# Poolings of a three-level graph U-Net: eight search rounds on one joined key, and the skip sums of the full graph cut into two, two and three column blocks

## What was changed

It does four things. The tanh is computed with its numerator and denominator interleaved and its end cases prepared on the side. The search takes eight rounds: four on the high key, then the low key is joined to it (high key minus its found border, times 65536, plus low key) and searched in four more rounds without the extra totals; kept nodes are written straight from the last border, and the tie test is read after that. Ranks, row numbers and picks take fewer VectorE steps, the picks come in two halves, and the node rows are stored in two parts. The skip sums of the full graph, formerly 3, 1 and 3 column blocks, are now 2, 2 and 3; those of the middle level, formerly 4 in the third search, are 3 there and 1 ahead of the first up convolution.

```diff
-        SKIP_PASSES = ((0, 0, 3, 0), (0, 3, 4, 7), (0, 4, BLOCKS, 0), (1, 0, 4, 0))
-        SKIP_OUT = (3, 4, 8, 12)
+        SKIP_PASSES = ((0, 0, 2, 0), (0, 2, 4, 6), (0, 4, BLOCKS, 0), (1, 0, 3, 0), (1, 3, 4, 3))
+        SKIP_OUT = (2, 4, 8, 11, 12)
...
-        RAW_ROUND = 2
+        LATE_SKIP_AT, LATE_SKIP = 5, 18
+        NODE_STORES = (((0, 12, 3), (12, TILES, L_RAW[0])), ((0, LEVEL_TILES[1], L_RAW[1]),))
...
-                    sp.dma_start(to, node_rows[lv]).then_inc(nodes_stored, DMA)
+                    for t0, t1, groups in NODE_STORES[lv]:
+                        sp.wait_ge(node_rows_out, before(L_RAW, lv) + groups)
+                        sp.dma_start(to[:, t0:t1, :], node_rows[lv][:, t0:t1, :]).then_inc(nodes_stored, DMA)
...
 tanh:
+                squared_at = mark(v.tensor_tensor(x2, x, x, ALU.mult))
+                mark(v.tensor_scalar(high, x, TANH_CLAMP, 1.0 - BELOW_1, ALU.is_ge, ALU.mult))
+                dve.wait_ge(dve_step, squared_at)
+                p_at = mark(v.tensor_scalar(p, x2, TANH_P[0], None, ALU.mult))
+                q_at = mark(v.tensor_scalar(to, x2, TANH_Q[0], None, ALU.mult))
+                for k, c in enumerate(TANH_P[1:-1]):
+                    dve.wait_ge(dve_step, p_at)
+                    p_at = mark(v.scalar_tensor_tensor(p, p, c, x2, ALU.add, ALU.mult))
+                    dve.wait_ge(dve_step, q_at)
+                    if k < 2:
+                        q_at = mark(v.scalar_tensor_tensor(to, to, TANH_Q[1 + k], x2, ALU.add, ALU.mult))
...
-                        step(v.tensor_scalar(base, base, -float(sum(WHOLE_STEPS)), None, ALU.add))
-                        step(v.tensor_scalar(above, key, base, 0.0, ALU.is_gt, ALU.add, accum_out=search[:, 16:17]))
-                        total(v.tensor_scalar(equal, key, base, 0.0, ALU.is_equal, ALU.add, accum_out=search[:, 17:18]))
-                        step(v.tensor_tensor(chosen, chosen, above, ALU.add))
-                        step(v.tensor_tensor(need, need, psum[:, 7, 0:1], ALU.subtract))
...
-                    narrow(key_hi, WHOLE_STEPS, step, total)
-                    narrow(key_lo, WHOLE_STEPS, step, total)
-                    v.tensor_tensor(tie[:], psum[:, 7, 1:2], need, ALU.is_gt).then_inc(tie_ready, 1)
+                    for n, size in enumerate(WHOLE_STEPS):
+                        look(key, base, n)
...
+                    step(v.scalar_tensor_tensor(wide_base, count, 65536.0, wide_base, ALU.mult, ALU.add))
+                    step(v.scalar_tensor_tensor(both, wide, wide_base, key_lo, ALU.subtract, ALU.add))
+                    for n, size in enumerate(WHOLE_STEPS):
+                        look(both, low_base, n)
+                        if n == 0:
+                            v.memset(exact, 0.0).then_inc(keys_ready, 1)
+                        more_lows(2)
+                        reached()
+                        step(v.scalar_tensor_tensor(low_base, count, float(size), low_base, ALU.mult, ALU.add))
+                    v.tensor_scalar(kept16[:, 0:tiles_here], both, low_base, -offset, ALU.subtract, ALU.is_ge).then_inc(kept_ready, 1)
+                    step(v.tensor_scalar(search[:, 32:32 + FAN], psum[:, 7, 0:FAN], need, 0.0, ALU.is_equal, ALU.add, accum_out=exact))
+                    v.tensor_scalar(tie[:], exact, 1.0, None, ALU.is_lt).then_inc(tie_ready, 1)
...
+                    for t0, t1 in pick_parts(level):
+                        v.tensor_tensor(picks[:, t0:t1], iota_lo[:].rearrange("p (o n) i -> p o n i", o=1).broadcast_to((P, t1 - t0, P, 2)),
+                                        slots_of[:, 1, 2 * t0:2 * t1].rearrange("p (t o i) -> p t o i", o=1, i=2).broadcast_to((P, t1 - t0, P, 2)),
+                                        ALU.is_equal).then_inc(picks_ready, 1)
...
 TensorE:
-            SKIP_AHEAD = (30, 40, 32)
-            SKIP_ROUNDS = ((36, 41, 46, 51, 56, 61, 66, 71, 78, 87), (46, 52, 58, 64, 70, 76, 82, 88, 94, 100), (38, 44, 50, 56, 62, 68, 74, 80, 86, 92))
+            SKIP_AHEAD = (30, 22, 20)
+            SKIP_ROUNDS = ((36, 41, 46, 51, 56, 57, 62, 67), (28, 34, 40, 46, 52, 58, 64, 70), (26, 32, 38, 44, 50, 56, 62, 68))
+            SKIP_PICK = ((70, 72, 77, 86), (73, 75, 78, 86))
+            RAW_AT = {1: (0,), 3: (1,), 4: (2,), 5: (3, 4), 6: (5,), 7: (6,)}
...
-                if below == 0:
-                    skip_sums(0, 99, skip_sizes(0))
-                else:
-                    skip_sums(2, 112, skip_sizes(2))
+                skip_sums(skips, SKIP_PICK[below][3], skip_sizes(skips))
...
+                        elif i == LATE_SKIP_AT:
+                            skip_sums(4, 0, LATE_SKIP)
...
-                        if below > 0:
-                            skip_sums(skips, done, 112 if below == 1 else skip_sizes(3))
+                        if below == PACKINGS:
+                            skip_sums(skips, done, skip_sizes(3))
+                            pe.wait_ge(skip_out, SKIP_OUT[3])
+                        else:
+                            skip_sums(skips, done, SKIP_PICK[below][0])
```

More of the change, by code:

```diff
@@ L106 @@
 TURN_BANKS = 3
+NODE_MIDDLE = 1562.0
 ROW = (PAD, 13 * P, 7 * P, 4 * P)
@@ L846, in _ @@
                     else:
-                        pool.wait_ge(nodes_stored, DMA * (lv + 1))
+                        pool.wait_ge(nodes_stored, DMA * before([len(stores) for stores in NODE_STORES], lv + 1))
                         for m in range(tiles_up):
@@ L925, in step, with mark @@
                 dve.wait_ge(dve_step, steps[0])
+            def mark(ins):
+                ins.then_inc(dve_step, 1)
+                steps[0] += 1
+                return steps[0]
             def rsqrt(to, of, half):
@@ L1649, in pick @@
                     x, p, x2, th = (tiny[:, k, 0:tiles_here] for k in range(5, 9))
+                    high, low, inverse, wide, both = (tiny[:, k, 0:tiles_here] for k in range(5))
                     at = search_at[level]
@@ L1653, in pick @@
                     equal, key, above, chosen = (r34(at + k * tiles_here, tiles_here) for k in range(4))
+                    base, need, count, low_base, wide_base, exact = (search[:, k:k + 1] for k in (0, 1, 2, 3, 12, 13))
+                    key_hi, key_lo = (node_rows[level][:, :, P + k] for k in range(2))
+                    mark(v.memset(base, 1.0))
+                    mark(v.memset(low_base, 1.0))
+                    mark(v.memset(need, float(LEVEL_NODES[level + 1])))
+                    if level == 0:
+                        mark(v.tensor_copy(node_rows[0][:, :, P + 3], dcol[:, 0, 0, :]))
+                        mark(v.tensor_copy(node_rows[0][:, :, P + 2], keys[:, 6, :]))
+                    elif level == 1:
+                        mark(v.tensor_copy(node_rows[1][:, :, P + 5], dcol[:, 1, 0, 0:tiles_here]))
+                        mark(v.tensor_copy(node_rows[1][:, :, P + 2:P + 5], packed_keys[:, :, 0:3]))
                     if level == 0:
@@ L1662, in pick @@
                         step(v.tensor_scalar(x, node_rows[level][:, :, P], pool_norm[:, level:level + 1], None, ALU.mult))
-                    tanh(th, x, p, x2)
-                    step(v.tensor_scalar(th, th, 0.0, None, ALU.add))
+                    tanh(th, x, p, x2, high, low, inverse)
                     sign, bits = p.bitcast(I32), th.bitcast(I32)
-                    key_hi, key_lo = (node_rows[level][:, :, P + k] for k in range(2))
+                    low_bits = x2.bitcast(I32)
                     step(v.tensor_scalar(sign, bits, 31, 0x7FFFFFFF, ALU.arith_shift_right, ALU.bitwise_and))
@@ L1705, in pick @@
-                    lows = [LOWS_FIRST]
[L1707 to L1712, removed]
+                    shifted = mark(v.tensor_scalar(sign, bits, 16, None, ALU.arith_shift_right))
+                    low_at = mark(v.tensor_scalar(low_bits, bits, 0xFFFF, None, ALU.bitwise_and))
+                    dve.wait_ge(dve_step, shifted)
@@ L1714, in more_lows @@
+                    key_at = mark(v.scalar_tensor_tensor(key, sign, 32769.0, kept, ALU.add, ALU.mult))
+                    dve.wait_ge(dve_step, low_at)
+                    key_lo_at = mark(v.tensor_scalar(key_lo, low_bits, 1.0, None, ALU.add))
+                    dve.wait_ge(dve_step, key_at)
+                    offset = float(sum(WHOLE_STEPS))
+                    lows = [LOWS_FIRST]
                     def more_lows(n):
@@ new lines, in reached @@
+                    def reached():
+                        dve.wait_ge(totals_out, totals[0])
+                        step(v.tensor_scalar(search[:, 48:48 + FAN], psum[:, 7, 0:FAN], need, 0.0, ALU.is_ge, ALU.add, accum_out=count))
+                    for n, size in enumerate(WHOLE_STEPS):
+                        look(key, base, n)
+                        if n == 0:
+                            mark(v.tensor_scalar(wide, key, offset, 65536.0, ALU.add, ALU.mult))
+                            mark(v.tensor_copy(key_hi, key))
+                            more_lows(1)
```

(78 more changed lines are left out.)

180 lines of the change are left out of this document (84 added, 96 removed).

## The computation

```python
def topk_pool(x, w, src, dst, mask, k):
    score = jnp.tanh((x * w).sum(-1) / jnp.sqrt((w * w).sum()))
    _, idx = jax.lax.top_k(score, k)
    ...
    return (x[idx], new_id[src], new_id[dst], mask2, idx)
...
x = gcn_conv(x, in_W, in_b, src, dst, mask, n)
for i in range(DEPTH):                      # DEPTH = 3
    x = gcn_conv(x, dn_W[i], dn_b[i], src, dst, mask, n)
    x = jax.nn.relu(bn_train(x, dn_g[i], dn_beta[i]))
    xs.append(x)
    k = int(RATIO * n)
    x2, src2, dst2, mask2, idx = topk_pool(x, pool_w[i], src, dst, mask, k)
    stack.append((src, dst, mask, idx, n))
    x, src, dst, mask, n = (x2, src2, dst2, mask2, k)
x = jax.nn.relu(gcn_conv(x, bot_W, bot_b, src, dst, mask, n))
for i in range(DEPTH):
    psrc, pdst, pmask, idx, pn = stack[DEPTH - 1 - i]
    xf = jnp.zeros((pn, x.shape[1]), x.dtype).at[idx].set(x)
    src, dst, mask, n = (psrc, pdst, pmask, pn)
    x = jnp.concatenate([xf, xs[DEPTH - 1 - i]], axis=1)
    x = gcn_conv(x, up_W[i], up_b[i], src, dst, mask, n)
    x = jax.nn.relu(bn_train(x, up_g[i], up_beta[i]))
return gcn_conv(x, out_W, out_b, src, dst, mask, n)
```

## Where the time went without the edit

| | us |
|---|---|
| median of 3 runs | 1093.03 (1090.64 to 1096.88) |
| span of the profiled execution | 1086.4 |
| TensorE matmul busy | 919.9 (85%) |
| VectorE busy | 611.1 (56%) |
| ScalarE busy | 404.8 (37%) |
| GpSimd busy | 69.5 (6%) |
| chain that ended last: TensorE / VectorE / ScalarE / DMA / issue | 58% / 27% / 5% / 3% / 3% |

### Profiler output for the unedited kernel

One profiled execution on the slowest core, in us unless ns is written; L12 is line 12 of the kernel. 1 busy time (PEld: TensorE's weight loads), 2 busy tenths in 40 slices (PEclk: granted clock), 3 DMA queues, 4 the chain that ended last, 5 costly groups with the idle time before them and its releaser, 6 DMA issues.

```text
span 1086.4 us, 17543 instructions
## 1 busy us (share of the span) xinstructions
PE 919.9 (85%) x7173; PEld 610.7 (56%) x7173; DVE 611.1 (56%) x1611; ACT 404.8 (37%) x897; POOL 69.5 (6%) x91
## 2 busy tenths in 40 slices
PE   2368999999999999999999887958875776778997
PEld 1256667866655567755755554654434444455655
DVE  5889999977749725542202672644623644535222
ACT  0879999963650102740100312652104401221200
POOL 4000000000000000000000005030033100020000
PEclk9979999999999999999999998989986797889999
DMA  5010000009800020030000026732123100141002
GB/s 161 1 28 2 2 2 1 2 13 398 347 2 1 1 60 2 1 121 1 1 1 1 1 61 232 207 94 104 33 62 92 50 2 0 31 181 63 3 1 61
DMA packets 39455, 65.84 MB, mean 61 GB/s; under 512 B 3605, under 2 KB 27390, under 8 KB 38853
## 3 DMA queue, kind: packets, MB, share of 16 engines
q1 hardware_dynamic: 34302, 45.14, 12.2%
q0 software_dynamic: 4176, 17.86, 5.2%
q10 hardware_dynamic: 886, 1.61, 0.5%
HBM read 28.29 MB, written 36.31 MB: 59 GB/s over the span
## 4 chain that ended last, share of the span: by engine, by line
PE 58%; DVE 27%; ACT 5%; another core or an unknown queue 3%; DMA 3%; issue 3%; POOL 0%; DVEq 0%; ACTq 0%; SPq 0%; POOLq 0%
PE psum L3004 25%; DVE region L1054 7%; PE psum L2525 6%; DVE region L1047 6%; PE psum L2413 6%; PE psum L2754 2%; PE psum L2490 2%; PE psum L2318 2%; PE psum L2951 2%; PE psum L2822 2%; DVE region L1643 2%; PE psum L2343 1%; PE psum L2831 1%; PE psum L2986 1%
## 5 line engine op out<-in xcount | busy, mean ns | idle before, releaser
L3004 PE MATMUL psum<-adj,region 128*128 128x448 fp8e4 (+1 forms) x1200 | 202.6, 329 | 0.1
L3004 PEld LDWEIGHTS psum<-adj,region 128*128 128x128 f16 x1200 | 116.6, 98 | 79.8 <-DVE region L1836 0.5
L2343 PE MATMUL psum<-region 128*128 128x200 bf16 (+2 forms) x1176 | 113.4, 232 | 25.1 <-DVE region L1054 16.8
L2343 PEld LDWEIGHTS psum<-region 128*128 128x128 bf16 x1176 | 94.8, 100 | 59.8 <-DVE region L1054 31.2
L2144 ACT ACTIVATE region<-psum 128x512 fp8e4<-128x512 f32 (+6 forms) x111 | 62.0, 597 | 85.3 <-PE psum L2986 24.6
L3004 PE MATMUL psum<-region 128*128 128x448 fp8e4 (+3 forms) x452 | 82.4, 343 | 12.1 <-DVE region L1836 12.1
L1986 ACT ACTIVATE adj<-psum 128x400 fp8e4<-128x400 f32 x196 | 86.7, 521 | 14.6 <-PE psum L2347 14.0
L2318 PE MATMUL psum<-adj,region 128*128 128x448 fp8e4 x350 | 92.1, 356 | 0.0
L1054 DVE TENSOR_TENSOR region<-iota_key,region 128x1200 bf16<-128x1200 bf16 x147 | 91.2, 673 | 0.0
L1643 DVE CAST region<-psum 128x512 fp8e4<-128x512 f32 (+2 forms) x87 | 47.7, 599 | 77.2 <-remote 29.5
L1047 DVE TENSOR_TENSOR region<-iota_lo,region 128x3072 bf16<-128x3072 bf16 x49 | 85.6, 1747 | 4.7 <-PE psum L2347 4.6
(11 more groups left out here) (375 smaller groups left out, 1278.7 us busy)
## 6 DMA issues: line engine op xcount, KB each, us to landing
both_table<-adj SPq DMA_DIRECT2D x1, 10000.0 KB, 28.7
adj_table<-adj SPq DMA_DIRECT2D x1, 10000.0 KB, 54.7
region<-dk_dram SPq DMA_DIRECT2D x2, 1568.0 KB, 6.2
adj_table<-region SPq DMA_DIRECT2D x1, 2704.0 KB, 9.3
half_table<-region SPq DMA_DIRECT2D x2, 832.0 KB, 5.3
both_table<-region SPq DMA_DIRECT2D x1, 1650.0 KB, 9.3
xs_dram<-nodebuf SPq DMA_DIRECT2D x1, 1600.0 KB, 5.2
nodebuf<-xs_dram SPq DMA_DIRECT2D x1, 1600.0 KB
```

Source lines behind the costliest of these rows:

```text
L2343: pe.matmul(psum[:, q % BUILD_BANKS, i * KEYS + k0:i * KEYS + k1], hot_lo[:, r, c, j, :, i], hot_key[:, r, c, j, k0:k1, i], start=(n == 0) ...
L3004: last = pe.matmul(psum[:, b if b < BLOCKS else LAST_BANK, 0:width], here[:, t, k, :], rows, start=(t == 0 and k == 0), stop=(t == n_src - ...
```

## Timing with the edit

| | before | after |
|---|---|---|
| median of 4 runs, us | 1091.84 (1089.96 to 1096.88) | 1067.27 (1064.55 to 1067.45) |
| span of the profiled execution, us | 1086.4 | 1065.6 |
| matmul / VectorE / ScalarE / GpSimd busy, us | 919.9 / 611.1 / 404.8 / 69.5 | 908.7 / 597.1 / 404.2 / 69.5 |

What follows compares the result with a forecast made beforehand. In the poolings a serial VectorE chain with short TensorE totals, then gathers, set the time. Savings of 9, 9 and 6.5 us make 24.5, less 2.5 for moved TensorE work: 22 us, so 1071 us, range 1064 to 1080.

Steps and rivals of the forecast that it cites:

- First pooling, 9 us to the first gather: First pooling, tanh to first gather: shorter tanh and keys, search, ranks and picks together save 9 us.
- 3 us for the tanh: First pooling, tanh and key steps: interleaved, with copies and clears moved out, 7.0 us become 4, so 3 us saved.
- 4.8 for a search without its two extra totals: First pooling, search and choice: 22.95 us become 18.2, eight rounds of 2.2 us and two steps, so 4.8 us saved.
- 1.5 for ranks and picks: First pooling, kept flags to first gather, 8.5 us: shorter ranks and halved picks save 1.5 us.
- The store of the node rows in two parts: First pooling: second part, about half as large and issued earlier, is expected not to hold the first gather.
- Second pooling, 9 us: Second pooling: same steps on narrower tiles, and skip sums queued ahead of its ranks are lost; 9 us saved.
- Third pooling, 6.5 us: Third pooling: no ranks, and the rest of its skip sums comes before its degrees; 6.5 us saved.
- Moved TensorE work, charged at 2.5 us: Gather waits of first and second pooling: moved skip sums, 9.6 and 7 us, mostly hide; 2.5 us charged, late block included.
- later rows are still arriving and the turns catch up: First pooling, second gather wait: 50 more products, 9.6 us, make the start slip by 8 us, but turns catch up.
- The late block, counted as a cost: The late block of 26 skip-sum products: counted as a cost within the 2.5 us charged for moved TensorE work.

## Review

### Why the prediction was right in its total, and where its terms were off

**The main cause.** The kernel is 24.6 us faster (1091.84 to 1067.27) because the serial chain of small VectorE steps and TensorE totals in each of the three poolings is shorter: 3.4, 3.3 and 3.2 us out of tanh and keys, and 5.1, 4.8 and 8.2 us out of the searches, 28.0 in all by the traces. The searches still have eight rounds; they lost their two extra totals and the steps around them. With two rounds added to each search, and with products for TensorE in them, the changed kernel took 1078.18 us, 10.9 more than without them, and the three searches were 10.1 us longer. With the old tanh alone put back it took 1074.54, 8.1 more by the ratios; in its trace the tanh and keys are 5.2 us longer and the searches behind them 4.0. So steps of the tanh and of the search lie on the path that sets the end. The extra totals were not put back by themselves.

**First pooling, 9 us to the first gather: right.** 9.6 were measured. The estimates of 3 us for the tanh, 4.8 for a search without its two extra totals, and 1.5 for ranks and picks came out at 3.4, 5.1 and 1.1. The store of the node rows in two parts did not hold the gather, as expected: the row numbers release it.

**Second pooling, 9 us: right.** 9.5 were measured up to its first gather.

**Third pooling, 6.5 us: too small.** 8.9 were measured. The search itself gave 8.2: in the kernel before, VectorE stood idle for 3.6 us between the tie test and the flags, and the profile shows nothing that it waited for. The changed kernel writes the flags ahead of the test, and the 3.6 us are gone from the path; that the test alone costs them was not tried. Another 0.8 us comes from two slow rounds of the kernel before, at a granted clock of 0.73. From the flags to the degrees it takes longer, 5.2 us against 2.8: the rest of the skip sums stands there, and TensorE waits 1.6 us for ScalarE to copy it.

**Moved TensorE work, charged at 2.5 us: this step failed, in both directions.** It said that the start of the turns slips in the waits for gathers but that "later rows are still arriving and the turns catch up", and counted the late block as a cost. The turns did not catch up: from the first gather to the degrees the first pooling lost 4.7 us, and in the second pooling the two gathers are 3.1 us further apart. With 42 of the 64 products in the wait of the second pooling left out, the kernel took 1061.93 us, 5.8 less by the ratios, and the gathers were 4.9 us closer. By their rows these 42 take 8.0 us, so about 3 of the 8 us hid, where the prediction had them mostly hidden. The copy that waits for the last of the 64 starts at 811.6 us, though that product ends at 803.3 by its row. The Trainium skill, page "Perfetto Trace Analysis", section "Summary: the profiler window per engine type", calls the end of a TensorE row an estimated one. The trace does not show it as the reason for the 8.3 us here: the granted clock fell from 1.00 to 0.50 by 806, which speaks for a TensorE that was idle by then, and the copy started when the last gathered rows had landed. What held it stays open.

The cut of the full graph's skip sums into two, two and three column blocks is no part of the gain. With three, one and three put back, the kernel took 1065.39 us, a ratio of 0.9759 against 0.9763.

**The late block, counted as a cost: it is a gain.** The 26 products ahead of the first up convolution stand around two gaps in which TensorE was idle for 3.6 and 1.1 us. With 24 of them left out the kernel was slower, 1068.73 us, by a ratio of 0.9794 against 0.9763, and the part behind the third pooling took 189.2 us in place of 185.6. The prediction looked at the products' time only. What it missed is TensorE's clock: without the block the granted clock was 0.50 to 0.56 of full speed in the stretch behind the first gap, and the pairs of fp32 products behind took 0.63 us each; with the block it was granted 1.00 and they took 0.39. The Trainium skill, page "TensorE: Matmul & The Clock Gate", section "What's actually happening", puts it as "the default state is throttled, and activity releases the throttle"; the traces agree, with a granted clock of 0.50 behind the idle gap and 1.00 behind the filled one, for the same products.

The two errors nearly cancel: 7.9 us lost in the waits, 4.4 gained at the end, 3.5 net against a charge of 2.5, beside the 2.4 us that the third pooling gave on top. That the total came so close is luck in this part: the serial chain was priced rightly, the moved work was not.

### What to carry to other kernels

A chain of small dependent steps is priced by counting the steps that it loses, each at its start-to-start time in the rows, even on a kernel whose TensorE is 85% busy. Work that is moved into an idle gap of TensorE has two effects that its own time does not show: whoever waits for its last product may start long after that product ends by its row, so read the start of the waiter; and the clock of the next products depends on whether the gap is filled. Filler in a gap in front of short serial products can pay even where it computes nothing (36 dummy products made a kernel 7.5 us faster by the ratios); filler in front of turns that wait for gathers can delay the next gather (64 products in place of 22 cost 4.9 us there).

### What the runs showed of the hardware that was not expected

- A search without idle gaps and one with them differ by TensorE's clock: two rounds more in each search, without products, cost 17.5 us at a granted clock of 0.76 and 0.72 in the second and third search, and with 36 dummy products in them 10.9 at 1.00.
- A longer VectorE stretch slows the TensorE totals after it. With the tanh 1.7 us longer, TensorE idled 3.0 us in front of the third search, and the first four rounds in it were 0.2 to 0.6 us longer, with six products at 2.12 us in place of 1.16 and a granted clock of 0.77 over the search.
- Dependent VectorE steps on 128x25 start 0.22 us apart with a wait on each, and two independent chains in turn have a step every 0.11 us on average: two chains for the price of one.
- While GpSimd's gathers run, TensorE, VectorE and ScalarE show gaps of several us that end when the last gathered rows have landed: in the second pooling ScalarE restarts 3.4 us after the start of the last gather instruction in the kernel before (818.04, 821.47) and 3.7 in the changed one (807.89, 811.59). Their cause stays open.
